# Attention: the output projection's bias of seven batches is added by GpSimd behind its rotation instead of by VectorE with the residual

**Profiler page.** One profiled execution on the slowest core, in us unless ns is written; L12 is line 12 of the kernel. 1 busy time (PEld: TensorE's weight loads), 2 busy tenths in 40 slices (PEclk: granted clock), 3 DMA queues, 4 the chain that ended last, 5 costly groups with the idle time before them and its releaser, 6 DMA issues. The chain is left out here.

```text
span 1587.7 us, 22699 instructions
## 1 busy us (share of the span) xinstructions
PE 1207.4 (76%) x7340; PEld 785.7 (49%) x7340; DVE 854.4 (54%) x2602; ACT 735.0 (46%) x1492; POOL 740.4 (47%) x1007
## 2 busy tenths in 40 slices
PE   3278995699998999998689953259994677379991
PEld 3267884122232232223578953237883466357881
DVE  6522344889998989884433338812222576512214
ACT  5333442377776767767334434313331555323332
POOL 4764565113335445333744435725554166625552
PEclk9999998799999999999799985569997767689996
DMA  3167774434535536420477743324432031124426
GB/s 127 54 208 215 212 218 142 130 87 146 163 83 156 161 98 167 133 57 10 153 219 219 222 140 90 125 55 147 131 107 78 27 117 34 39 75 146 132 84 175
DMA packets 163844, 201.75 MB, mean 127 GB/s; under 512 B 19152, under 2 KB 131408, under 8 KB 163728
## 3 DMA queue, kind: packets, MB, share of 16 engines
q1 hardware_dynamic: 141264, 160.56, 35.0%
q0 software_dynamic: 18304, 37.65, 6.9%
q10 hardware_dynamic: 4160, 2.10, 0.5%
HBM read 133.86 MB, written 66.12 MB: 126 GB/s over the span
## 5 line engine op out<-in xcount | busy, mean ns | idle before, releaser
L682 POOL DMA_INDIRECT expert_out<-arena x316 | 303.2, 959 | 331.4 <-DVE arena L1971 235.9
L926 ACT ACTIVATE arena<-PS,arena 128x256 f32<-128x256 f32 (+1 forms) x440 | 240.0, 567 | 424.3 <-PE PS L1289 424.2
L988 ACT ACTIVATE arena<-PS 128x512 f32<-128x512 f32 x512 | 285.9, 595 | 134.0 <-PE PS L1359 133.1
L2033 DVE TENSOR_REDUCE arena<-PS 128x2 f32<-128x1024 f32 x256 | 302.3, 1219 | 18.6 <-PE PS L1371 17.7
L1306 PE MATMUL PS<-arena 128*128 128x128 f32 x2528 | 300.3, 275 | 3.5 <-DVE arena L1971 3.5
L1289 PE MATMUL PS<-arena 128*128 128x256 f32 (+2 forms) x1136 | 301.9, 414 | 0.0
L1306 PEld LDWEIGHTS PS<-arena 128*128 128x128 f32 x2528 | 296.7, 192 | 9.0 <-issue 5.1
L1971 DVE TENSOR_TENSOR arena<-PS,arena 128x256 f32<-128x256 f32 (+1 forms) x110 | 59.5, 541 | 414.2 <-PE PS L1306 413.8
L1289 PEld LDWEIGHTS PS<-arena 128*128 128x128 f32 x1136 | 199.2, 195 | 77.3 <-issue 63.7
L1359 PE MATMUL PS<-arena 96*128 96x512 bf16 x512 | 169.7, 388 | 8.0 <-ACT arena L988 3.9
L660 POOL DMA_INDIRECT dispatched<-arena x128 | 123.6, 966 | 78.5 <-DVE arena L1804 41.9
(11 more groups left out here) (277 smaller groups left out, 1414.2 us busy)
## 6 DMA issues: line engine op xcount, KB each, us to landing
arena<-experts SPq DMA_DIRECT2D x110, 578.0 KB
qk_products<-arena SPq DMA_DIRECT2D x48, 384.0 KB, 4.4
arena<-qk_products SPq DMA_DIRECT2D x64, 288.0 KB
YC<-expert_out SPq DMA_DIRECT2D x48, 256.0 KB, 3.3
arena<-dispatched SPq DMA_DIRECT2D x32, 322.5 KB, 3.1
arena<-dispatched SPq DMA_DIRECT2D x78, 129.0 KB, 2.6
arena<-qk_products SPq DMA_DIRECT2D x64, 128.0 KB, 5.1
dispatched<-ZERO SPq DMA_DIRECT2D x16, 322.5 KB, 4.7
```

The source lines that it names most:

```text
L682: pool.indirect_dma_start(YK, bass.IndirectOffsetOnAxis(ap=ID[:, r, s:s + 1], axis=0), YS[:, r, s, :], None).then_inc(s_yo[r], 16)
L926: act.activation(HT[:, c % PAIR, q, 0:S * P], hidden_chunk(S, q), func, bias=WE[:, r, 2 * DFF + q:2 * DFF + q + 1]).then_inc(s_g, 1)
L988: act.activation(PT[:, G % 2, j, k, :], bank(4 + k % 2), ACT.Exp, scale=float(1.0 / np.sqrt(HD))).then_inc(s_exp, 1)
L2033: dve.tensor_reduce(MX[:, G % 2, head:4:2, a], PS[:, 1024 * w:1024 * w + 1024].rearrange("p (a b) -> p a b", a=2), AX_X, ALU.max).then_inc ...
```

**Timings so far.**

| | before |
|---|---|
| median of 3 runs | 1585.05 us (1581.66 to 1586.65) |
| profiled execution, its own time | 1589.55 us |
| span of its profile | 1587.7 us |
| TensorE matmuls busy | 1207.4 us (76%) |
| VectorE busy | 854.4 us (54%) |
| ScalarE busy | 735.0 us (46%) |
| GpSimd busy | 740.4 us (47%) |
| granted TensorE clock, mean | 0.892 |

**Computes.**

```python
x = x + 0.5 * _L0_ffn_ref(_layernorm(x), ...)      # 8 experts, top 2
x = x + _L0_attn_ref(_layernorm(x), Wq, bq, Wk, bk, Wv, bv, Wo, bo)
x = x + 0.5 * _L0_ffn_ref(_layernorm(x), ...)
x = x + 0.5 * _L1_ffn_ref(_layernorm(x), ...)      # 16 experts, top 2, limited capacity
x = x + _L1_attn_ref(_layernorm(x), ...)           # linear attention
x = x + 0.5 * _L1_ffn_ref(_layernorm(x), ...)

def _L0_attn_ref(x, ...):
    q = (x @ Wq.T + bq).reshape(B, L, H, hd)       # k and v alike
    q, k = _apply_rope(q, cos, sin), _apply_rope(k, cos, sin)
    scores = einsum('bqhd,bkhd->bhqk', q, k) / sqrt(hd)
    out = einsum('bhqk,bkhd->bqhd', softmax(scores), v).reshape(B, L, D)
    return out @ Wo.T + bo
```

**Change tried.** VectorE no longer adds `bo` to X in the residual of batches 1 to 7. GpSimd adds it to the same tiles of X, one batch at a time, as a fourth instruction of `rotate(b)`, behind the third part of the rotated q and k; this is before the attention's own result is added to X and after the batch's norm has read it. VectorE waits for that add before the residual. Batch 0, which `rotate` does not handle, is left as it was.

```diff
+        s_bo = sem("output_bias_added")
...
 def rotate(b):
...
                     pool.wait_ge(s_mid, b)
                     pool.tensor_tensor(QP[:, 2], QR[:, :, :], QP[:, 1], ALU.subtract).then_inc(s_lo, 1)
+                    xb = X[:, b * GT:b * GT + GT, :]
+                    pool.tensor_tensor(xb, xb, wt("bo").unsqueeze(1).to_broadcast((P, GT, D)), ALU.add)\
+                        .then_inc(s_bo, 1)
...
 def residual(b):
                     dve.wait_ge(s_op, b + 1)
+                    if b > 0:
+                        dve.wait_ge(s_bo, b)
                     xb = X[:, b * GT:b * GT + GT, :]
                     dve.tensor_tensor(xb, bank(7).rearrange("p (a b) -> p a b", a=GT), xb, ALU.add)\
                        .then_inc(s_od, 1)
                     dve.wait_ge(s_od, b + 1)
-                    chain(dve.tensor_tensor(xb, xb, wt("bo").unsqueeze(1).to_broadcast((P, GT, D)), ALU.add))
+                    if b == 0:
+                        chain(dve.tensor_tensor(xb, xb, wt("bo").unsqueeze(1).to_broadcast((P, GT, D)), ALU.add))
                     group_stats(b * GT).then_inc(s_stats, 1)
```

**Estimate beforehand.** It took the attention to run in lock step, TensorE 93% and VectorE 91% busy, with little slack in the residual's step. Savings of 6 x 0.6 + 0.7 = 4.3 us gave 1580.8 us, between 1575 and 1587.

**Effect.** New time over old: 1.0033, so close to no change.

The kernel became slower: 1590.6 us median of 19 runs (1586.78 to 1596.29), against 1585.58 us for the kernel before, run beside it. The ratio is 1.0033, with a 95% interval of 1.0020 to 1.0046. One of the 19 runs of the kernel before was far off, at 1938.58 us (the others: 1581.3 to 1595.3), and is left out of the ratio.

The account below looks back on a forecast made before the run.

Parts of the forecast that it names:

- the saving: In the residual's long steps: six gains of about 0.6 us each plus 0.7 us in the tail, 4.3 us.
- the price on GpSimd: Behind the last rotated part: seven GpSimd adds, about 1 us each, where nothing on TensorE's path waits.
- The rival that was named: GpSimd's added 1 us pieces hold up VectorE's small operations or row dispatch: about 1592 us; chance of slower 0.11.

**Why the prediction was wrong.**

**The main cause.** GpSimd's bias add, put behind the rotation, runs just when VectorE does the first half of the combine of the next batch but one (a batch's expert rows times gate, plus X), and holds it up: the combine took 2.17 us instead of 1.14 us at 421 us. TensorE waits for the reductions behind it, and in some batches its clock falls as well. The same kernel with nothing changed but the add's moment, some microseconds later, took 1579.1 us where the kernel before took 1583.7 us; the kernel before with an unrelated GpSimd add in the change's place took 1593.1 us; with GpSimd fills, which read nothing, 1584.9 us.

**Right: the saving.** The prediction said that the residual's step is one of the long ones, so that each add taken off VectorE shortens it by 0.6 us, and by 0.7 us in the tail, 4.3 us in all. Measured: 0.73 us in each of five batches, nothing in the sixth (in its step, VectorE has no reductions left to do and slack), and all of it in the tail, where the distance from the last residual add to TensorE's next transposes fell from 5.49 us (764.19 to 769.68) to 4.76 us (766.92 to 771.68). That is 5 x 0.73 + 0.73 = 4.4 us. That it comes so near to 4.3 us is in part luck: six gains of 0.6 us were forecast, and five of 0.73 us came. The kernel with the add put off, which has this saving without the hold, is faster by 4.6 us between medians, with a ratio of 0.9972 (0.9954 to 0.9990, so 1.6 to 7.3 us). With the bias left out on both engines the gain between medians was 2.4 us, too little to tell from none (ratio 0.9963 to 1.0006). So the gain in each step is shown by the traces, and the times agree with it but do not fix its size.

**Wrong: the price on GpSimd.** The step that failed is "about 1 us each, behind the last rotated part, where nothing on TensorE's path waits for it". The size was near (1.27 us each), and it is true that no semaphore makes TensorE wait for this add, and that the one that VectorE waits for was met long before. But VectorE waited for it without one. In four batches the combine took 2.06, 2.17, 1.53 and 1.90 us instead of 1.14 to 1.16 us, 3.1 us together. From TensorE's matmuls ahead of each of these combines to those behind it the changed kernel lost 0.89, 2.61, 1.32 and 2.34 us on the kernel before, 7.2 us together. The clock stayed at 1.00 behind the first and fell to a mean of 0.83 over ten microseconds behind the other three, so about half of the loss goes with the lower clock; in the third the gathered rows also came 0.6 us later. In one batch more, where the rows came late (VectorE waited 2.9 us for the DMA) and the add was over by then, it gained 0.27 us.

**What the two traces cannot fix.** About 1 us more was lost at 675 to 690 us, where both kernels have a stretch of lower clock. The gain of the residuals taken off, that makes 7.9 us lost between 365 us and the tail; the five savings there are 3.65 us: 4.2 us net. The changed kernel had come to this point 1.5 us ahead. It had been 2.55 us ahead at the first combine under an add (308.56 against 311.11 us), which took 2.75 us instead of 1.73 us; but with the add put off, too, the lead fell there by 0.9 us, so little of that loss is the add's. These are single executions, and the one of the kernel with fills drifts by 5.6 us around 680 us with a median no different from that of the kernel before. So the 5.0 us between the medians is not added up from them; it agrees with the saving of 4.4 us and the 9.4 us that the unrelated add cost.

**The rival that was named.** The prediction's way to a slower kernel had GpSimd's added pieces hold up VectorE's small operations, such as a cast, or push the dispatches back, and end at 1592 us, with a chance of 0.11. The holding was right and the victim wrong: the combine, with two operands in SBUF, not the small casts. With the add put off, the dispatches come 2.8 us later still, and that kernel is the faster one. That 1592 us lies near 1590.6 us is luck: it was worked out with 1 us a batch and no gain, where the gain was there and the price was more than the 7 us reckoned (9.4 us for the unrelated add).

**What could have been read beforehand.** Two things were there. The combine's line in the kernel before has a median of 347 ns and a maximum of 945 ns, and that one slow instruction, at 311 us, lies under GpSimd's last subtraction of the rotation (309.90 to 311.90 us). And the timeline has the combine at 422.04 us, 0.01 us after that subtraction's end in its batch, so whatever is put right behind the subtraction lands on the combine. "Behind the rotation" was read as a place in GpSimd's program, where it is idle later; the prediction's rows of VectorE are those around the residual, the place work is taken from, and none is from the place where it is put.

**The rule that bears on it.** The Trainium skill, page "SBUF — State Buffer", section "Who interferes with whom", says that a VectorE instruction with two SBUF inputs contends with a GpSimd instruction that reads SBUF, though not with one that only writes it; the page's "Summary: rules for kernel authors" adds that the one issued second waits for the other's end. The runs agree where they bear on it: the combine took 2.17 and 2.20 us under a GpSimd add, 1.14 us under GpSimd fills, and reductions that read PSUM took 4.62 us for four with or without the add over them. In all four batches of the changed kernel the add began first, by 0.04 to 0.68 us, and the held instruction ended about 0.15 us behind the add's end. Whether GpSimd waits in its turn when VectorE is first, no run here shows.

**What to carry to other kernels.**

Before work goes to GpSimd, look at what VectorE does in the microseconds in which it will run there. Here a GpSimd add that reads SBUF, laid over VectorE instructions with two operands in SBUF, held them up for what was left of it (up to 1.03 us of its 1.27 us), while reductions from PSUM under the same add took no longer. If the place is bad, a wait that moves the work by a few microseconds can be enough; here it turned +5.0 us into -4.6 us. The hold shows as a longer duration of the VectorE instruction and not as a wait on GpSimd, so a line's maximum beside its median is the row to read.

**What the runs showed of the hardware that was not expected.**

- A held VectorE instruction appears in the trace as a long one, up to 1384 ns for an instruction of 347 ns, while the GpSimd add that holds it keeps 1272 ns.
- The hold lasts until the GpSimd instruction is over: held instructions that began 0.04, 0.15, 0.31 and 0.68 us behind the add's start took 1384, 1271, 1109 and 747 ns.
- GpSimd's add of 128x512 took 1.27 us where its subtraction of 128x1024 took 2.0 us: half the width cost 64% of the time, not half.
- A stall of about 1 us cost 2.61 and 2.34 us where TensorE's granted clock then fell, and 0.89 and 0.92 us where it did not. It differed between two batches of one kernel in which TensorE had waited the same 1.1 and 0.74 us, and from kernel to kernel for the same batch; what decides it was not tested.
